# Gate and up products ahead of the router, the down products summed chunk by chunk, and threshold takes spread over four stages

## The edit

In the experts stage, TensorE does gate and up of chunk 0 first, then the router; the coefficient matmul of a chunk comes 4 steps later, and its down matmuls 6 steps after its gate and up, added into two banks that stay open over all chunks. VectorE multiplies Silu by up at once into a ring of 8 and multiplies the coefficients in 4 steps later. ScalarE's share of the weight split follows each Silu. Threshold takes: 16 new ones in the graph attention stage (one per head and layer), 12 instead of 28 in the experts stage.

```diff
@@ gat_stage, VectorE
+                    def take(h):
+                        thresholds.take(dve, 1)
...
-                    rounds(l, lambda k: search.slots(search.dve_slot, dve, k), ((invert_and_copy, 0), (mask_scores, 1)), ())
+                    rounds(l, lambda k: search.slots(search.dve_slot, dve, k), ((invert_and_copy, 0), (mask_scores, 1)), ((take, 0),))
@@ experts_stage
-    TAKES = 2
+    LAG, AHEAD, RING = 4, 3, 8
...
-        product = st.sbuf("moe_product", [P, 2, OWN])
+        product = st.sbuf("moe_product", [P, RING, OWN])
...
+        GATE, UP, WEIGHT, ROUTED, OUT = 0, 2, 4, 6, 6
...
+        def steps(run):
+            for i in range(CH + LAG + AHEAD):
+                run(i, lambda part, k: part(k) if 0 <= k < CH else None)
@@ TensorE
-                pe.wait_ge(loaded, 48)
-                pe.wait_ge(routers_ready, 1)
-                ...router matmuls, wait for coeff_ready, transposes, wait for coeff_copied...
-                for k in range(CH):
-                    wait(pe, product_ready, k - 1)
-                    for bank, weight in ((0, gate), (2, up)):
-                        split_matmuls(...)
-                    nc.tensor.matmul(psum[:, 4 + k % 2, 0:OWN], owner[:, k, :], coeff_t[:],
-                                     start=True, stop=True).then_inc(gate_mm, 1)
-                pe.wait_ge(hidden_ready, CH)
-                for t in range(OT):
-                    split_matmuls(nc, psum[:, 6 + t, :], ..., CH).then_inc(out_mm, 1)
+                def gate_and_up(k):
+                    wait(pe, silu_ready, k - 1)
+                    wait(pe, multiplied, k - 1)
+                    for bank, weight in ((GATE, gate), (UP, up)):
+                        last = split_matmuls(...)
+                    last.then_inc(gate_mm, 1)
+                    if k == 0:
+                        route()
+                def weigh(k):
+                    if k == 0:
+                        ...wait for coeff_ready, transposes, wait for coeff_copied...
+                    wait(pe, product_ready, k - 1)
+                    nc.tensor.matmul(psum[:, WEIGHT + k % 2, 0:OWN], owner[:, k, :], coeff_t[:],
+                                     start=True, stop=True).then_inc(weight_mm, 1)
+                def put_out(k):
+                    pe.wait_ge(hidden_ready, k + 1)
+                    for t in range(OT):
+                        for n, (i, j) in enumerate(SPLIT_PRODUCTS):
+                            last = nc.tensor.matmul(psum[:, OUT + t, :], hidden[i][:, k, t * P:(t + 1) * P],
+                                                    down[j][:, k, :], start=(k == 0 and n == 0),
+                                                    stop=(k == CH - 1 and n == len(SPLIT_PRODUCTS) - 1))
+                        if k == CH - 1:
+                            last.then_inc(out_mm, 1)
+                def run(i, at):
+                    at(gate_and_up, i)
+                    at(weigh, i - LAG)
+                    at(put_out, i - LAG - AHEAD + 1)
@@ ScalarE
+                def silu(k):
+                    act.wait_ge(gate_mm, k + 1)
+                    wait(act, multiplied, k - 1)
+                    nc.scalar.activation(act_out[:, k % 2, :], ..., ACT.Silu).then_inc(silu_ready, 1)
+                    if k == 0:
+                        act.wait_ge(shifted, 1)
+                        nc.scalar.activation(logits[:], logits[:], ACT.Exp).then_inc(exp_ready, 1)
+                    split.act_turn(act, k)
...
+                def run(i, at):
+                    at(silu, i)
+                    at(copy_coefficients, i - LAG)
+                    at(take_high, i - LAG - 1)
@@ VectorE
+                def multiply(k):
+                    dve.wait_ge(silu_ready, k + 1)
+                    wait(dve, hidden_ready, k - RING + 1)
+                    nc.vector.tensor_tensor(product[:, k % RING, :], act_out[:, k % 2, :], psum[:, UP + k % 2, 0:OWN],
+                                            ALU.mult).then_inc(multiplied, 1)
+                    if k == 0:
+                        shift_logits()
+                    if k == 1:
+                        find_coefficients()
+                    thresholds.take(dve, 1)
...
+                def run(i, at):
+                    at(multiply, i)
+                    at(weigh, i - LAG)
+                    at(take_low, i - LAG - 1)
```

More of the change, by code:

```diff
@@ L413, in choose, with gat_stage @@
         chain.done(nc.vector.tensor_tensor(self.scales[:, at], self.base[:, at], best, ALU.mult))
-def gat_stage(nc, x_res, x_last, mask, search, psum, ident, gates, share, w):
+def gat_stage(nc, x_res, x_last, mask, search, thresholds, psum, ident, gates, share, w):
     H, FO = 8, 64
@@ L2175, in experts_stage @@
         coeff_t = st.sbuf("moe_coeff_t", [E, OWN])
-        more = product[:].rearrange("p a n -> p (a n)")[:, 0:OT * E * E].rearrange("p (t e f) -> p t e f", e=E, f=E)
-        same = act_out[:].rearrange("p a n -> p (a n)")[:, 0:OT * E * E].rearrange("p (t e f) -> p t e f", e=E, f=E)
+        more = st.sbuf("moe_more", [P, OT, E, E])[:]
+        same = st.sbuf("moe_same", [P, OT, E, E])[:]
         loaded = st.sem("moe_loaded")
@@ L2190, in experts_stage @@
         silu_ready = st.sem("moe_silu_ready")
-        scaled = st.sem("moe_scaled")
+        multiplied = st.sem("moe_multiplied")
+        weight_mm = st.sem("moe_weight_mm")
         product_ready = st.sem("moe_product_ready")
@@ L2197, in experts_stage @@
         threshold_ready = st.sem("moe_threshold_ready")
+        GATE, UP, WEIGHT, ROUTED, OUT = 0, 2, 4, 6, 6
+        turned_at = slice(OWN, 2 * OWN)
+        def steps(run):
+            for i in range(CH + LAG + AHEAD):
+                run(i, lambda part, k: part(k) if 0 <= k < CH else None)
         with nc.Block() as block:
@@ L2216, in _ @@
             def _(pe):
-                pe.wait_ge(loaded, 48)
-                pe.wait_ge(routers_ready, 1)
-                for t in range(OT):
[L2220 to L2229, removed]
-                for k in range(CH):
-                    wait(pe, product_ready, k - 1)
-                    for bank, weight in ((0, gate), (2, up)):
-                        split_matmuls(nc, psum[:, bank + k % 2, 0:OWN],
-                                      lambda i, c: weight[i][:, c, k * P:(k + 1) * P],
-                                      lambda j, c: xt[j][:, c, :], DC)
-                    nc.tensor.matmul(psum[:, 4 + k % 2, 0:OWN], owner[:, k, :], coeff_t[:],
-                                     start=True, stop=True).then_inc(gate_mm, 1)
@@ L2238, in _ @@
-                pe.wait_ge(hidden_ready, CH)
-                for t in range(OT):
-                    split_matmuls(nc, psum[:, 6 + t, :], lambda i, k: hidden[i][:, k, t * P:(t + 1) * P],
-                                  lambda j, k: down[j][:, k, :], CH).then_inc(out_mm, 1)
+                def gate_and_up(k):
+                    wait(pe, silu_ready, k - 1)
+                    wait(pe, multiplied, k - 1)
+                    for bank, weight in ((GATE, gate), (UP, up)):
+                        last = split_matmuls(nc, psum[:, bank + k % 2, 0:OWN],
+                                             lambda i, c: weight[i][:, c, k * P:(k + 1) * P],
+                                             lambda j, c: xt[j][:, c, :], DC)
+                    last.then_inc(gate_mm, 1)
+                    if k == 0:
+                        route()
@@ new lines, in route @@
+                def route():
+                    pe.wait_ge(loaded, 48)
+                    pe.wait_ge(routers_ready, 1)
+                    for t in range(OT):
+                        terms = [(c, i, j) for c in range(DC) for i, j in ((0, 0), (0, 1), (0, 2), (1, 0), (1, 1))]
+                        for n, (c, i, j) in enumerate(terms):
+                            last = nc.tensor.matmul(psum[:, ROUTED, t * E:(t + 1) * E], xt[i][:, c, t * P:(t + 1) * P],
+                                                    routers[j][:, c, :], start=(n == 0), stop=(n == len(terms) - 1))
+                    last.then_inc(logits_mm, 1)
@@ new lines, in weigh @@
+                def weigh(k):
+                    if k == 0:
+                        pe.wait_ge(coeff_ready, 1)
+                        for t in range(OT):
+                            last = nc.tensor.transpose(psum[0:E, ROUTED, OWN + t * P:OWN + (t + 1) * P], coeff[:, t, :],
+                                                       ident[:])
+                        last.then_inc(coeff_turned, 1)
+                        pe.wait_ge(coeff_copied, 1)
+                    wait(pe, product_ready, k - 1)
+                    nc.tensor.matmul(psum[:, WEIGHT + k % 2, 0:OWN], owner[:, k, :], coeff_t[:],
+                                     start=True, stop=True).then_inc(weight_mm, 1)
@@ L2243, in _ @@
+                def run(i, at):
+                    at(gate_and_up, i)
+                    at(weigh, i - LAG)
+                    at(put_out, i - LAG - AHEAD + 1)
+                steps(run)
```

(57 more changed lines are left out.)

## What the kernel has to compute

```python
def _L2_ffn_ref(hidden_states, router_w, gate_w, up_w, down_w):
    H, I, E, K = (512, 192, 8, 2)
    x = hidden_states.reshape(-1, Hd)
    probs = softmax(x @ router_w.T)
    w, sel = top_k(probs, K)
    w = w / where(sum(w) == 0, 1.0, sum(w))
    coeff = sum(one_hot(sel, E) * w[..., None], axis=1)
    g = einsum('th,eih->eti', x, gate_w)
    u = einsum('th,eih->eti', x, up_w)
    y = einsum('eti,ehi->eth', silu(g) * u, down_w)
    return einsum('eth,te->th', y, coeff)

def _L3_xattn_ref(h, ...):                   # only the threshold
    ...
    k = max(1, int(n * 0.3))                 # 153 of 512
    threshold = top_k(sim, k)[0][:, :, -1:]  # sim depends on ctx_512 alone
    ...
```

## The kernel as it stood

| what | value |
|---|---|
| median of 3 runs | 1376.63 us (1372.39 to 1380.13) |
| profiled execution, its own time | 1370.15 us |
| its span (slowest core, core 1) | 1368.4 us |
| spans of the eight cores | 1344.3 to 1368.4 us |
| busy over the span | PE 939.8 us (69%), DVE 936.0 (68%), ACT 639.1 (47%), POOL 436.8 (32%) |
| mean granted TensorE clock, core 1 | 0.824 |

### Its profile

The page is one execution under the profiler, slowest core; times in us unless marked ns, Lnnn a source line. Parts: engine busy times, 40 slices in busy tenths (PEclk is TensorE's granted clock), DMA queues, the critical chain, the costliest instruction groups (busy, mean ns, idle before and its releaser), DMA issues. The chain is left out here.

```text
span 1368.4 us, 15695 instructions; the slowest of 8 cores (1344.3 to 1368.4 us)
## 1 busy us (share of the span) xinstructions
PE 939.8 (69%) x5224; PEld 471.4 (34%) x5224; DVE 936.0 (68%) x1500; ACT 639.1 (47%) x1225; POOL 436.8 (32%) x376
## 2 busy tenths in 40 slices
PE   1558787975456577766998677889344868567557
PEld 0223334342222122223632234445234633245224
DVE  4556665367686699999487668677597877449630
ACT  2347753463564366656287445433023338524122
POOL 3502221120543255437262422100072049425100
PEclk9757996898667799887599789999856979878769
DMA  5600100001542011117610100000330024233100
GB/s 136 141 0 0 30 2 16 16 1 31 178 154 61 31 32 31 32 31 254 215 39 17 39 16 1 0 1 0 101 145 1 1 77 144 68 124 101 41 10 16
DMA packets 25537, 79.91 MB, mean 58 GB/s; under 512 B 4177, under 2 KB 5842, under 8 KB 20978
## 3 DMA queue, kind: packets, MB, share of 16 engines
q1 hardware_dynamic: 20338, 70.52, 16.2%
q10 hardware_dynamic: 5120, 8.39, 2.7%
HBM read 69.98 MB, written 0.52 MB: 52 GB/s over the span
## 5 line engine op out<-in xcount | busy, mean ns | idle before, releaser
L282 POOL TENSOR_SCALAR ss_below<-ss_unit 128x1024 uint8<-128x1024 f32 x256 | 288.9, 1129 | 542.8 <-PE psum L308 471.9
L305 PE MATMUL psum<-ss_stack,ss_minus 128*64 128x512 f16 x1024 | 245.9, 442 | 140.2 <-ACT ss_error L352 106.0
L388 DVE TENSOR_REDUCE ss_errors<-ss_error 128x16 f32<-128x1024 f32 x256 | 299.1, 1211 | 52.8 <-ACT ss_error L352 47.9
L352 ACT ACTIVATE ss_error<-psum 128x512 f32<-128x512 f32 x512 | 273.9, 608 | 74.8 <-PE psum L308 46.3
L308 PE MATMUL psum<-ss_below,ss_add 128*64 128x512 fp8e4 x1024 | 243.1, 435 | 0.0
L305 PEld LDWEIGHTS psum<-ss_stack,ss_minus 128*64 128x64 f16 x1024 | 72.4, 120 | 300.1 <-issue 231.7
L308 PEld LDWEIGHTS psum<-ss_below,ss_add 128*64 128x64 bf16 x1024 | 75.9, 123 | 35.0 <-issue 22.3
L600 PE MATMUL psum<-gat_probs_t,gat_feat 128*64 128x512 f32 (+1 forms) x128 | 51.1, 549 | 13.4 <-ACT gat_sum_t L684 13.4
L1663 POOL TENSOR_SCALAR qw_clipped<-qw_level 128x2048 bf16<-128x2048 int8 x8 | 21.0, 2628 | 116.4 <-DVE qw_level L1685 116.3
L1716 PE MATMUL psum<-ident,qw_w 128*128 128x128 f32 x128 | 26.0, 386 | 46.1 <-DVE qw_w L1638 19.4
L767 DVE COPY gat_probs_t<-psum 128x512 f32<-128x512 f32 (+1 forms) x32 | 17.8, 556 | 55.5 <-PE psum L588 55.5
(11 more groups left out here) (410 smaller groups left out, 1927.9 us busy)
## 6 DMA issues: line engine op xcount, KB each, us to landing
ss_w<-in_w_quantised SPq DMA_DIRECT2D x16, 512.0 KB, 4.3
ss_stack<-ss_halves ACTq DMA_DIRECT2D x64, 128.0 KB, 2.4
bf_whole<-in_d_w SPq DMA_DIRECT2D x8, 1024.0 KB, 7.3
qw_w<-in_w_quantised SPq DMA_DIRECT2D x8, 1024.0 KB, 15.2
lw_wq<-in_Wq SPq DMA_DIRECT2D x4, 1024.0 KB, 6.9
out_weights<-in_Wo SPq DMA_DIRECT2D x4, 1024.0 KB, 6.6
s_whole<-in_W0g SPq DMA_DIRECT2D x4, 1024.0 KB, 5.7
s_whole<-in_W1g SPq DMA_DIRECT2D x16, 256.0 KB, 2.6
```

What stands on the lines that cost most here:

```text
L282: self.nc.gpsimd.tensor_scalar(self.below[:, n % self.RING, :], self.unit[:, g % self.UNITS, :], -1.0 / (FIRST + s), QMAX, ALU.mult, ALU.a ...
L305: nc.tensor.matmul(acc[half(row), :], self.minus[:], self.stack[:, g % self.UNITS, row, at], start=True, stop=False)
L352: self.nc.scalar.activation(self.error[:, n % self.ERRORS, k * 512:(k + 1) * 512], self.psum[:, self.bank_of[2 * n + k], :], ACT.Square, b ...
L388: nc.vector.tensor_reduce(self.errors[:, g % 2, :, s], self.blocks(self.error[:, n % self.ERRORS, :]), AX.X, ALU.add).then_inc(self.summed, 1)
```

## Forecast, written ahead of the run

The prediction took the weight split to pace the experts stage, with down matmuls behind it. From 1376.6 us, less 15 in that stage, plus 4 in graph attention, it summed to 1365.6, predicting 1365 us, 8 in 10 between 1355 and 1376.

## Timing with the edit

The kernel now needs 0.53% less time.

| | before | after |
|---|---|---|
| median, 11 runs each | 1376.76 us | 1371.15 us |
| ratio, 95% interval | | 0.9947 [0.9922, 0.9971] |
| profiled execution, its own time and span | 1370.15, 1368.4 us | 1368.81, 1367.0 us |

The change makes the kernel faster by 0.53%, about 7 us; the two medians lie 5.6 us apart, and the ratio is taken without the executions in which one die ran slower at a lower granted clock. A caution for the traces: the profiled execution of before ran 6.6 us under its median. On three of its cores (2, 6 and 7) a stage that the change doesn't touch took 121 us instead of 135. So the two spans differ by 1.4 us only, and the gain has to be looked for stage by stage.

What follows compares the result with a forecast made beforehand.

Steps and rivals of the forecast that it cites:

- -15 us in the experts stage: Experts stage: with the split starting earlier and half the down matmuls left behind it, it ends near 1276 instead of 1291 us.
- +4 us in graph attention: Graph attention stage: 16 added takes, about 22 us of VectorE work, mostly fall into idle time and are charged 4 us.
- Gate and up of the first chunk go ahead of the router, so the weight split starts 13 us sooner.: Experts stage start: chunk 0's gate and up move to 1195 us, the first split piece to near 1204, 13 us earlier.
- The split keeps its 59 us, since its transfers pace it.: Experts stage loop: the weight split, waiting for its transfers through two buffers, still lasts 59 us and ends near 1263.
- Half of the down products hide behind the split.: Experts stage end: six chunks of down matmuls, 8.6 us, and four coefficient matmuls, 0.7 us, remain after the split.
- Fewer takes give the experts stage nothing, since VectorE isn't its pace.: Experts stage: taking 16 takes out gains nothing more, since VectorE no longer sets the pace.
- Sixteen takes in graph attention cost 4 us, as they fall into idle time.: Graph attention: VectorE idles 43 us before its copies, TensorE waits 10 us for them; most takes fit, 4 us charged.
- Nothing else moves.: Other stages: the forecast sum has terms only for the experts stage, -15 us, and graph attention, +4 us.
- The strongest way to the other side: Graph attention: takes delay every round's copies, costing 22 us against 13 gained; near 1384 us; slower by over 0.5%: 0.11.

## Afterwards

### Why the prediction was right, and where its terms were off

The forecast was 1365 us with 1355 to 1376, by -15 us in the experts stage and +4 us in graph attention. Measured: 1371.15 us, a ratio of 0.9947 [0.9922, 0.9971]. Direction and range hold. By the ratio the gain is 7.3 us, about two thirds of the 11.6 us forecast (1376.6 to 1365), and by the medians 5.6 us, about half. Both terms came out worse than forecast: -12.7 and +9.7 us. The main cause of the outcome: the new order of the experts stage alone makes the kernel 0.92% faster (ratio 0.9908 [0.9875, 0.9941], stage 103.5 to 92.7 us), and moving 16 takes into graph attention alone makes it 0.48% slower (1.0048 [1.0021, 1.0075]). Within the experts stage the residual is written 12.6 us sooner: 13.6 from the earlier start of the weight split, less 6.8 since the split takes longer, and 5.8 from the shorter tail behind it. The forecast had 13, nothing and 2. So its 15 us were nearly met with the parts in other proportions, two errors partly cancelling.

**Gate and up of the first chunk go ahead of the router, so the weight split starts 13 us sooner.** Right: the first piece comes at 8.3 us of the stage instead of 21.9, 13.6 us sooner.

**The split keeps its 59 us, since its transfers pace it.** Wrong by 7 us: it took 65.4 us. Up to its eighth piece it kept the old pace (28.4 us, before 28.7); the ninth came 5.0 us late and the last 7.0. With all down products out of the loop it still took 63.4 us, so TensorE's heavier loop accounts for about 2. The rest goes with waits by program order: after its first five chunks TensorE stood for 7.0 us (7 to 11 on all cores) until ScalarE, which had pieces of the split in front, copied the coefficients, and ScalarE then stood 5.9 us for TensorE. Copying them 8 us sooner gave back 1.5 us of the stage only, because the same wait came again at the first down product (7.0 us on one core, 2.6 to 7.6 on all, behind ScalarE's next pieces), and the late piece was then the twelfth. That both waits together hold the missing time is argued, not shown.

**Half of the down products hide behind the split.** Right in kind, undersized: the forecast shortened the stretch behind the split by about 2 us, and the time from the split's end to the residual fell by 5.8, from 17.2 to 11.4 us. Part of that is TensorE's granted clock in this stretch, 1.00 after and 0.87 to 0.99 before, which the forecast didn't have. With the down products put back behind the loop, the stage grew by 7.8 us and the kernel was slower than before (1.0019 [1.0003, 1.0034]). Without the spread down products the rest of the new order, early start together with coefficients multiplied in 4 steps late, is worth 2.3 us in the stage.

**Fewer takes give the experts stage nothing, since VectorE isn't its pace.** Nearly right, although VectorE was busy 95% of the late loop: taking 16 of 28 away in the old order cut the stage by 2.6 us, with the split ending at the same 80.4 us; in the new order, by 1.9 us. The 2.6 us came at the end of the loop, where the first down matmul started 2.2 us sooner.

**Sixteen takes in graph attention cost 4 us, as they fall into idle time.** The step that failed most in proportion: the stage grew by 9.7 us (8.7 with the takes moved alone). The prediction read VectorE's 43 us of idle time before its copies as room, and TensorE's wait for the copies as a small 10 us. The takes did not fall into that idle time: between 100 and 330 us it was 55.5 us before and 55.9 after. In the second layer it lay in a few large gaps (12 and 14 us), and a take per head stood in every head, with or without a gap: TensorE's wait for the copies rose from 10.3 to 17.7 us. Of the 9.7 us about 5 came in the first layer's eight heads (92.7 to 97.9 us) and about 3 in the second layer's (72.0 to 74.7). With the same takes in two lots near the gaps of the second layer the stage took 311.1 us instead of 316.9. The second layer with the step before it then took 125.9 us, against 123.0 without takes and 126.4 with its eight takes one per head, and the first layer, with no takes, took 93.8.

Part of the first layer's loss goes with the clock: on cores with the same granted clock there (0.85) the eight heads took 91.6 us before and 93.0 with takes, while cores at 0.79 took over 99 us. Of 32 cores with takes in the first layer 11 were at 0.79; of 24 without, none was below 0.80, where the heads took 95.3 us. That the takes cause the lower clock isn't shown, but it isn't refuted for the first layer either: the run with two lots took the takes out of that layer.

**Nothing else moves.** Missed: the learned graph stage behind it took 33.9 us instead of 31.3 on the median core (33.6 and 32.3 in the mean of eight). Its instructions are the same; the granted clock was 0.65 against 0.72. Such a long stage (33 us or more) was seen on 38 of 40 cores with the new order and on 6 of 16 with the old. What in the new order brings it was not tested.

The strongest way to the other side, all takes' 22 us on the path, did not happen: at most 10 of them arrived.

### What to carry to other kernels

Before moving work to "an engine that idles", look at where its idle time lies: the same 16 operations cost the stage 9.7 us as one per iteration and 3.9 us as two lots beside the long gaps. Then look again, in the same window, whether that idle time shrank; here it had not (55.5 and 55.9 us). An engine that is 95% busy in a stretch may still not be its pace; take work off it alone and see. An early start of a feeder can be worth little while the work behind it stays in one block: with the down products in one block the feeder started 13 us sooner and the stage gained 2.3 us, the late coefficients included; with them spread over the loop it gained 10.1 (100.9 to 90.8 us). Then the order of instructions within a shared engine becomes the next wait. And add up a table of stages before trusting it: here the three stages' changes add up to 0.4 us of gain (1.7 in means over the cores), where whole executions gained 5.6 to 7.3.

### What the runs showed of the hardware

Small VectorE operations stretched to the length of a GpSimd one. After, core 4, timeline of GpSimd and VectorE while the coefficients are worked out:

```profile
1214.77 4.07 POOL L1832 TENSOR_TENSOR w_low<-s_whole,w_high 128x2048 bf16<-128x2048 f32 x1 [19.21 <-ACT w_high L1818]
...
1217.65 0.16 DVE L2328 TENSOR_REDUCE moe_lsum<-moe_logits 128x2 f32<-128x16 f32 x1
...
1218.05 0.82 DVE L2330 TENSOR_TENSOR moe_logits<-moe_logits,moe_lsum 128x16 f32<-128x16 f32 x1
...
1219.16 4.06 POOL L1832 TENSOR_TENSOR w_low<-s_whole,w_high 128x2048 bf16<-128x2048 f32 x1 [0.32 <-ACT w_high L1818]
1219.23 4.14 DVE L2335 TENSOR_TENSOR moe_same<-moe_logits 128x128 f32<-128x128 f32 x1
1223.40 0.29 DVE L2336 TENSOR_TENSOR moe_same<-moe_same,moe_earlier 128x128 f32<-128x128 f32 x1
...
1225.52 4.06 POOL L1832 TENSOR_TENSOR w_low<-s_whole,w_high 128x2048 bf16<-128x2048 f32 x1 [2.30 <-ACT w_high L1818]
1225.60 4.00 DVE L2348 TENSOR_TENSOR moe_coeff<-moe_coeff,moe_lsum 128x16 f32<-128x16 f32 x1
```

An operation of 0.29 us took 4.14 (its repeat in shape at 1223.40 took 0.29) and one that took 0.18 us in the kernel before took 4.00: each began 0.07 to 0.08 us after a GpSimd operation and ended within 0.2 us of it, while a reduction at 1217.65, inside an earlier GpSimd operation, took its 0.16 us. A product of two SBUF inputs inside that same operation, at 1218.05, took 0.82 us instead of 0.18 and ended with it. The Trainium skill, "SBUF — State Buffer", section "Who interferes with whom", says that a VectorE instruction with two SBUF inputs contends with a GpSimd instruction that reads SBUF, and one with a single SBUF input, outside the 2-port perf modes, doesn't. These rows agree. The old order kept this arithmetic ahead of the split and paid nothing. The new one puts it beside the split: it takes some 8 us longer on this core, and some 5 us on the other seven, where only one operation took 4.1 us. TensorE's wait of 9.2 us for moe_product holds this stretch, since that product stands behind it in VectorE's program. The split had not lost time by then, its eighth piece being on time, so nothing shows that it cost the stage anything.

TensorE's granted clock was 0.85 in the last 34.5 us of the old order's loop, with TensorE busy for 22.2 of them, and 1.00 in the last 29.7 us of the new order's, with 28.8 busy. After the 8.9 us of waiting ahead of the old order's down matmuls it was at the lower of its two levels for the first nine of them (0.43 us apart, then 0.22).
